# First mixer: keys by tokens as a product of their own, low halves of the keys on VectorE

### What does this kernel compute?

```python
up = xs @ W_up.T
x_m, z = (up[..., :INNER], up[..., INNER:])
...
x_act = jax.nn.silu(x_conv)
xa = x_act.reshape(B, S, NB, BS)
q = jnp.einsum('bsnd,nod->bsno', xa, Wq).reshape(B, S, INNER)
k = jnp.einsum('bsnd,nod->bsno', xa, Wk).reshape(B, S, INNER)
...
kh = k.reshape(B, S, NH, DH).transpose(0, 2, 1, 3) / np.sqrt(DH)
...
D = jnp.exp(logD - m)
Cmat = jnp.einsum('bhid,bhjd->bhij', qh, kh) * D
norm = jnp.maximum(jnp.abs(Cmat.sum(-1, keepdims=True)), jnp.exp(-m))
h_cell = jnp.einsum('bhij,bhjd->bhid', Cmat / (norm + EPS), vh)
```

### What does the change do?

The keys by tokens are no longer transposed from a copy: PE computes them again, with the activations as the stationary operand and gk as the moving one, twelve f16 matmuls of 128 columns in place of four f32 transposes. ACT keeps only the f16 high copy. The low half is subtracted on DVE, straight from the PSUM bank, and that subtraction (kf_lo) now frees the bank instead of ACT's read (kf_hi).

```diff
--- before.py
+++ after.py
@@ -252,7 +252,7 @@
             if kind == "heads":
                 return heads_read, at[0] + 1
             if kind == "kf":
-                return kf_hi, 2 * at[0] + at[1] + 1
+                return kf_lo, 2 * at[0] + at[1] + 1
             if kind == "kt":
                 return kt_ready, kept(at[0])
             if kind == "v":
@@ -424,9 +424,9 @@
 
             def key_tokens(k):
                 o = claim("kt", k)
-                pe.wait_ge(kf_hi, 2 * (k // 2) + 2)
                 for m in range(MC):
-                    t = pe.transpose(o[:, m * P:(m + 1) * P], kf32[:, m, in_pair(k)], K["ident"])
+                    t = product3(pe, o[:, m * P:(m + 1) * P], [xa16[k // TU % 2][:, a, m, chunk_cols(k)] for a in (0, 1)],
+                                 [gk[:, a, m, :] for a in (0, 1)], True, True)
                 t.then_inc(ring_full, 1)
 
             def decays(k):
@@ -846,8 +846,7 @@
                 if gp >= 1 and i == 0:
                     act.wait_ge(kf_lo, 2 * gp)
                 src = bank("kf", gp, i)[:, :].rearrange("p (m t) -> p m t", m=2)
-                act.activation(kf16[gp % 2][:, 0, 2 * i:2 * i + 2, :], src, ACT.Identity)
-                act.activation(kf32[:, 2 * i:2 * i + 2, :], src, ACT.Identity).then_inc(kf_hi, 1)
+                act.activation(kf16[gp % 2][:, 0, 2 * i:2 * i + 2, :], src, ACT.Identity).then_inc(kf_hi, 1)
 
             def read_values(k):
                 act.wait_ge(ring_full, full("v", k))
@@ -1057,11 +1056,6 @@
                                    ALU.subtract).then_inc(args_ready, 1)
                 pool.drain()
 
-            def low_keys(gp, i):
-                pool.wait_ge(kf_hi, 2 * gp + i + 1)
-                pool.tensor_tensor(kf16[gp % 2][:, 1, 2 * i:2 * i + 2, :], kf32[:, 2 * i:2 * i + 2, :],
-                                   kf16[gp % 2][:, 0, 2 * i:2 * i + 2, :], ALU.subtract).then_inc(kf_lo, 1)
-
             def decayed_queries(k):
                 pool.wait_ge(bc_ready, carried(k))
                 pool.tensor_tensor(xs[k % 2][:, :, :], xa[k // TU % 3][:, :, chunk_cols(k)], xs[k % 2][:, :, :],
@@ -1144,8 +1138,6 @@
             pool.wait_ge(K["ident_in"], 16)
             pool.tensor_copy(ident16[:, :], K["ident"]).then_inc(consts_hi, 1)
             exp_args(0)
-            low_keys(0, 0)
-            low_keys(0, 1)
             for u in range(NU):
                 on, nxt, nxt2, old = 0 <= u < NU, u + 1 < NU, u + 2 < NU, u >= 1
                 k = TU * u
@@ -1155,9 +1147,6 @@
                 if on:
                     decayed_queries(k + 1)
 
-                if on:
-                    low_keys(2 * u + 1, 0)
-                    low_keys(2 * u + 1, 1)
                 if old:
                     normed(2 * u - 1)
                 if u >= 2:
@@ -1184,9 +1173,6 @@
                     exp_args(u + 1)
                 if on:
                     decayed_queries(k + 3)
-                if nxt:
-                    low_keys(2 * u + 2, 0)
-                    low_keys(2 * u + 2, 1)
                 if on:
                     skip_part(2 * u + 1)
 
@@ -1309,6 +1295,12 @@
                 dve.wait_ge(m_mid, u + 1)
                 dve.tensor_tensor(part[u % 2][0:NR, :], row_r[64:96, :], part[u % 2][64:96, :],
                                   ALU.subtract).then_inc(parts_ready, 1)
+
+            def low_keys(gp, i):
+                dve.wait_ge(kf_hi, 2 * gp + i + 1)
+                dve.tensor_tensor(kf16[gp % 2][:, 1, 2 * i:2 * i + 2, :],
+                                  bank("kf", gp, i)[:, :].rearrange("p (m t) -> p m t", m=2),
+                                  kf16[gp % 2][:, 0, 2 * i:2 * i + 2, :], ALU.subtract).then_inc(kf_lo, 1)
 
             def weigh(g):
                 dve.wait_ge(s_full, g + 1)
@@ -1511,6 +1503,8 @@
             gate_max(0)
             max_rest(0)
             max_low(0)
+            low_keys(0, 0)
+            low_keys(0, 1)
             taps(1, 0)
             weigh(0)
             taps(1, 1)
@@ -1543,6 +1537,8 @@
                     token_moments(2 * u - 2)
 
                 if on:
+                    low_keys(2 * u + 1, 0)
+                    low_keys(2 * u + 1, 1)
                     take(g + 1)
                     weigh(g + 3)
                 if old:
@@ -1585,6 +1581,8 @@
                 if u == NU - 1:
                     token_moments(2 * u - 1)
                 if nxt:
+                    low_keys(2 * u + 2, 0)
+                    low_keys(2 * u + 2, 1)
                     max_low(u + 1)
 
                 if on:
```

### What did one profiled run look like?

The page is one execution under the profiler, slowest core; times in us unless marked ns, Lnnn a source line. Parts: engine busy times, 40 slices in busy tenths (PEclk is TensorE's granted clock), DMA queues, the critical chain, the costliest instruction groups (busy, mean ns, idle before and its releaser), DMA issues.

```text
span 1246.6 us, 24628 instructions
## 1 busy us (share of the span) xinstructions
PE 1110.1 (89%) x8916; PEld 803.1 (64%) x8916; DVE 921.1 (74%) x2232; ACT 757.9 (61%) x1488; POOL 665.6 (53%) x742
## 2 busy tenths in 40 slices
PE   5887988899889978997899989999989989899996
PEld 4666776667566756776566667666656566566664
DVE  5568878697878787776676775788888885766654
ACT  5575776658575766662666757464747553776662
POOL 2124555645555646676235566665666664166465
PEclk9998988889998999898999999999999999999998
DMA  9000000000000000000520200062515342224001
GB/s 294 1 1 2 2 1 1 1 2 1 2 2 1 1 2 1 2 2 1 156 99 2 89 2 1 2 118 51 103 35 102 52 93 81 74 76 128 17 18 51
DMA packets 98344, 52.05 MB, mean 42 GB/s; under 512 B 70884, under 2 KB 93544, under 8 KB 98000
## 3 DMA queue, kind: packets, MB, share of 16 engines
q1 hardware_dynamic: 97808, 49.89, 15.9%
q10 hardware_dynamic: 416, 0.59, 0.1%
HBM read 29.50 MB, written 4.19 MB: 27 GB/s over the span
## 4 chain that ended last, share of the span: by engine, by line
issue 16%; POOL 12%; PE 10%; POOLq 7%; DVE 4%; DVEq 1%; ACT 1%
PE ps L88 3%; PE ps L90 3%; PE ps L89 3%; POOL y L2036 2%; POOLq L2610 2%; POOLq L2617 2%; POOL m_y L2618 2%; POOL y L2022 1%; POOL X L2025 1%; POOL y L2019 1%; ACT y L1967 1%; POOL u L2050 1%; POOLq L2011 1%; DVE m_mn L2722 1%; POOLq L2635 1%
## 5 line engine op out<-in xcount | busy, mean ns | idle before, releaser
L88 PE MATMUL ps<-w,hp 128*128 128x256 f16 x768 | 210.7, 274 | 12.9 <-ACT m_y L2545 4.6
L89 PE MATMUL ps<-w,hp 128*128 128x256 f16 x768 | 210.8, 274 | 0.0
L90 PE MATMUL ps<-w,hp 128*128 128x256 f16 x768 | 210.7, 274 | 0.0
L2170 DVE TENSOR_TENSOR hp<-ps,hp 128x512 f16<-128x512 f32 x128 | 87.9, 688 | 74.4 <-ACT ps L1960 74.1
L1959 ACT ACTIVATE hp<-ps,b 128x512 f16<-128x512 f32 x128 | 89.2, 697 | 55.8 <-PE ps L90 54.1
L831 ACT ACTIVATE m_dbuf<-m_lw,m_cols 128x128 f32<-128x128 f32 x256 | 73.1, 372 | 60.3 <-PE m_lw L484 59.9
L88 PE MATMUL ps<-uf,w 128*128 128x512 f16 x256 | 97.1, 379 | 6.6 <-DVE uf L2145 3.1
L88 PEld LDWEIGHTS ps<-w,hp 128*128 128x128 f16 x768 | 75.6, 98 | 34.3 <-issue 8.0
L89 PE MATMUL ps<-uf,w 128*128 128x512 f16 x256 | 97.0, 379 | 0.0
L90 PE MATMUL ps<-uf,w 128*128 128x512 f16 x256 | 97.0, 379 | 0.0
L89 PEld LDWEIGHTS ps<-w,hp 128*128 128x128 f16 x768 | 75.6, 98 | 17.1
(11 more groups left out here) (408 smaller groups left out, 3507.4 us busy)
## 6 DMA issues: line engine op xcount, KB each, us to landing
s<-in_e_w SPq DMA_DIRECT2D x30, 512.0 KB, 4.1
out<-X SPq DMA_DIRECT2D x7, 512.0 KB, 2.9
X<-in_x SPq DMA_DIRECT2D x3, 1024.0 KB, 11.3
sb<-in_e_b SPq DMA_DIRECT2D x16, 128.0 KB, 5.9
X<-in_x SPq DMA_DIRECT2D x2, 512.0 KB, 7.4
m_sz<-in_blocks SPq DMA_DIRECT2D x1, 1024.0 KB, 8.2
s<-in_e_w SPq DMA_DIRECT2D x8, 128.0 KB, 2.6
m_sel<-in_sel SPq DMA_DIRECT2D x1, 768.0 KB
```

Of the source, the lines that this page charges most:

```text
L88: pe.matmul(out, a[0], b[0], start=start, stop=False)
L89: pe.matmul(out, a[0], b[1], start=False, stop=False)
L90: return pe.matmul(out, a[1], b[0], start=False, stop=stop)
L2170: dve.tensor_tensor(hp[:, h % 2, 1, j, :], bank(i)[:, :], hp[:, h % 2, 0, j, :], ALU.subtract).then_inc(h_lo, 1)
```

### How fast was the old version?

| what | before |
|---|---|
| time, median of 3 | 1247.89 us |
| the profiled execution's own time | 1248.37 us |
| its span | 1246.6 us |
| PE busy | 1110.1 us (89%) |
| PE weight loads busy | 803.1 us (64%) |
| DVE busy | 921.1 us (74%) |
| ACT busy | 757.9 us (61%) |
| POOL busy | 665.6 us (53%) |
| mean granted TensorE clock | 0.962 of full |
| busy in 250 to 300 us: PE, DVE, ACT, POOL | 47.08, 40.95, 33.49, 24.86 us |
| busy in 300 to 350 us: PE, DVE, ACT, POOL | 40.45, 43.02, 31.67, 30.64 us |

### Faster or slower?

The kernel now needs 2.3% more time.

The changed kernel takes 1276.13 us (median of 4 runs, 1274.41 to 1278.13), the kernel before 1246.03 us beside it; the ratio is 1.0234, 95% interval 1.0209 to 1.0258. It is slower by 2.3%; by the ratio that is about 29 us. The profiled execution has a span of 1275.2 us at a mean granted TensorE clock of 0.954 (before 1246.6 us at 0.962).

A forecast was written before the change was run, and what follows sets the result against it. The prediction took the first mixer to be bound by PE, about nine tenths busy, and DVE handing work to each other. It summed 1247.9 + 5.6 + 3.8 - 3 = 1254 us, range 1243 to 1264 us.

The forecast's parts named there:

- falls where PE has other work, so most is absorbed: First mixer, first pair of a block's DVE subtractions: most of its share of DVE's added 2.8 us a block costs nothing.
- the second pair fills DVE's idle 1.06 us and delays what follows by about 0.8 us: First mixer, ahead of the last part of the gate maxima: DVE's second pair fills idle time, still delaying by 0.8 us.
- the delay ahead of the x halves: First mixer, x halves behind the second pair: PE already waits 1.68 us, so 7 x 0.8 = 5.6 us is added.
- The product as 7.6 us of PE's time: First mixer, twelve products replacing four transposes: 0.27 us by 28 chunks, 7.6 us, perhaps half, 3.8 us, on the path.
- 3 us given back: First mixer: fewer POOL passes beside DVE and shorter ACT stretches return 3 us, estimated from 19.6 us taken from ACT.
- 1.2 us earlier: Strongest opposite case, 7 blocks: ACT's shorter copies release maxima, exponentials and x halves earlier, giving 1240 us; faster by over 0.5%: 0.20.

### Why was the prediction wrong?

The forecast was 1254 us, 1243 to 1264 us; 1276.13 us was measured. The direction was the likeliest one, the size was not: the effect was five times the 6 us forecast.

The main cause of the 29 us is where two operations came to stand in the order of work, not the product, and not the amount of DVE's new work by itself. One is DVE's first pair of subtractions in a block, which now frees a PSUM bank and stands behind some 4 us of other DVE work. The other is a POOL product of 1.90 us (the skip product), which moved forward when the two subtractions ahead of it left POOL, and now stalls a small DVE instruction, the last part of the gate maxima, from 0.78 to 2.0 us in each of seven blocks. With the first pair moved ahead of the additions and moments the kernel took 1261.88 us, with POOL's skip product held back until DVE had made the last part of the maxima 1258.35 us, and with both 1247.21 us, a ratio of 0.9979 (0.9953 to 1.0005) to the kernel before, though all work of the change was in it.

- That the first pair "falls where PE has other work, so most is absorbed": this step failed, and it is about half of the loss. I asked when PE would need the low halves, and not when it would need the bank. The diff lets the subtraction free the bank. The four banks are used in turn, so the second product for z (the gate branch), which comes four claims later, needs that bank again. DVE had the additions and moments to do first, so PE stood for up to 2.6 us in a block, 11.4 us in all. Subtracting earlier took 14 us off.
- That the second pair fills DVE's idle 1.06 us and delays what follows by about 0.8 us: this came true for the start of what follows, and the term left out the stall behind it. From the end of the middle part of the maxima to the start of the last part it was 1.05 us before and 1.91 us after, 0.86 us more. To the end of the last part it was 1.82 us before (308.97 to 310.79) and 3.90 us after (325.14 to 329.04), 2.1 us more. The subtractions took what was forecast, 0.69 us each; the other 1.2 us are the small instruction that went from 0.78 to 2.0 us because it now begins 0.05 us behind POOL's product of 1.90 us. Holding that product back left 2.18 us between the same two ends and took 18 us off.
- That the delay ahead of the x halves, for which PE already waits, passes through to PE: right in kind. Of the 2.1 us, 1.67 us reached the start of PE's matmul with the x halves; PE's wait there grew by 2.1 us, from 1.68 to 3.78 us, because PE also got there sooner. With the skip product held back this matmul came as soon as before the change (5.09 us behind the middle part, 5.13 us before).
- The product as 7.6 us of PE's time, of which 3.8 us on the path: the first was nearly right (0.67 us against 0.43 us for a chunk, 6.7 us for 28), the 3.8 us did not come. With the product alone the kernel took 0.9987 of the time before (0.9972 to 1.0001); it runs where PE would have waited.
- 3 us given back by fewer POOL passes beside DVE and shorter ACT stretches: no row stood behind this size. Some DVE time was given back. Four groups of DVE instructions in the first mixer (the taps of three columns, the low halves of the activations, and two small ones of the statistics) went from 46.5 to 38.7 us over the span, though no run shows how much of it is on the path. But the same change in POOL's list had the larger effect the other way: taking two subtractions of 1.17 us out moved POOL's next product forward onto DVE's small instruction. ACT's shorter copies brought nothing that shows: the last part of the maxima begins later after the change, not 1.2 us earlier.
- The clock was not in the sum. Behind the 2.62 us gap of one block PE goes at the 1.2 GHz level (0.50 granted from 292.79 to 295 us, 1.00 ahead of the gap). Over the span (1 - 0.962) x 1246.6 = 47 us of full clock were withheld before and (1 - 0.954) x 1275.2 = 59 us after. As an estimate from these, at most some 11 of the 29 us are clock; how much of it fell in idle time isn't shown.

What stays open is what DVE's added work costs by itself. The kernel with both moves also lost the 0.5 us stall that the kernel before had in each of seven blocks, 3.5 us, so up to about that much may be hidden in its equality; no run holds the skip product back in the kernel before.

### What carries over to other kernels?

When the reader that frees a ring buffer changes, look up who claims that buffer next and where the new reader's instruction stands in its own engine's list: the time at which the data is needed says nothing about the time at which the bank is. When work leaves an engine that shares something with a neighbour, what follows it moves forward; ask what that meets. If an instruction's mean in the trace is far above others of its shape, look at the neighbour's timeline, for such a stall is counted as busy and no list of waits has it. And once a loss is placed, try the order of the same work before giving the change up: here two moves of a few lines took the time back to that of the kernel before.

### What did the hardware show that was not expected?

A DVE instruction of 32x128 with two operands in SBUF took 0.28 us with POOL idle, 0.78 us behind a POOL product that ended during it, and 1.98 to 2.00 us when it began 0.05 us after a POOL product of 1.90 us. A subtraction of 128x512 took 685 ns with one operand in PSUM. With both in SBUF two took 1.29 us together while POOL was idle, and one took 1681 ns on average over the first mixer; in one block, where the pair took 3.82 us beside POOL's products, POOL's skip product went from 1.90 to 2.15 us as well. The 128x512 subtractions from PSUM kept 0.69 us in every block, at 325.37 us too, where POOL ran its product for the queries from 325.56 us.

The Trainium skill, "SBUF — State Buffer", section "Who interferes with whom", says that a DVE instruction with two SBUF inputs contends with a GpSimd instruction that reads SBUF, and that with at most one SBUF input, outside the modes that use two ports for one input, there is no contention. Its section "SBUF: two separate sides" says that whichever of the two starts first has the shared ports for the whole instruction. These traces agree: DVE's 0.28 us became 1.99 us and ended 0.14 us behind POOL's 1.90 us, which had begun 0.05 us ahead of it, and the subtraction from PSUM kept its 0.69 us beside POOL's product.
